# Quarter areas for the accumulators' stores and loads, and an earlier place for W's blocks in the queue

**Profiler page.** How to read it: one execution, slowest core, us unless ns; L and a number is a source line. 1 busy time by engine, 2 the same in 40 slices (tenths; PEclk the granted TensorE clock), 3 DMA queues, 4 the chain that set the end, 5 groups by cost and what they waited for, 6 DMA issues and landing times.

```text
span 2360.0 us, 28275 instructions
## 1 busy us (share of the span) xinstructions
PE 2216.1 (94%) x10208; PEld 1025.4 (43%) x10208; DVE 1565.8 (66%) x2701; ACT 905.1 (38%) x1589; POOL 966.0 (41%) x715
## 2 busy tenths in 40 slices
PE   4999999999999899979898998988989999999998
PEld 2444444444444444444343443433344444444443
DVE  4887777877777676667566565575566665655753
ACT  3777776777777676451101111011152111111110
POOL 1121211211221111264334344343458876877775
PEclk7999999999999999989999999999999999999999
DMA  4677777877777967454655646546566677677673
GB/s 126 164 180 172 175 182 171 179 180 174 180 176 173 190 149 196 134 165 125 188 169 153 207 122 182 179 133 189 168 200 189 170 212 213 175 207 201 175 224 95
DMA packets 606379, 409.76 MB, mean 174 GB/s; under 512 B 522784, under 2 KB 540192, under 8 KB 589600
## 3 DMA queue, kind: packets, MB, share of 16 engines
q1 hardware_dynamic: 601632, 391.18, 62.6%
q10 hardware_dynamic: 4608, 16.78, 2.6%
HBM read 181.41 MB, written 100.66 MB: 120 GB/s over the span
## 4 chain that ended last, share of the span: by engine, by line
PE 26%; issue 11%; DMA 9%; POOL 6%; DVE 4%; SPq 2%; ACT 1%; POOLq 0%; DVEq 0%; ACTq 0%
DMA xr<-x_scratch 7%; POOL xr L1078 3%; PE ps_a L1362 2%; PE ps_b L1364 2%; PE ps_a L1364 2%; PE ps_b L1362 2%; PE ps_b L1363 2%; PE ps_a L1363 2%; PE ps_c L1364 2%; PE ps_c L1362 2%; PE ps_c L1363 2%; DVE u32n L1264 1%; PE ps_d L1364 1%; PE ps_d L1363 1%; PE ps_d L1362 1%
## 5 line engine op out<-in xcount | busy, mean ns | idle before, releaser
L1078 POOL TENSOR_TENSOR xr<-xr,run 128x512 f32<-128x512 f32 x256 | 346.2, 1366 | 363.7 <-DVE run L1280 328.1
L1179 ACT ACTIVATE un<-u32n 128x512 f16<-128x512 f32 x192 | 115.4, 625 | 831.1 <-DVE u32n L1264 537.9
L358 POOL TENSOR_TENSOR ul<-u,uh 128x512 f16<-128x512 f32 x128 | 155.8, 1221 | 645.6 <-ACT uh L421 535.6
L753 PE MATMUL ps_s<-pt,vh 128*128 128x512 f16 x1024 | 308.6, 383 | 12.4 <-issue 12.4
L1269 DVE TENSOR_TENSOR un<-u32n,un 128x512 f16<-128x512 f32 x192 | 261.5, 1380 | 72.3 <-ACT un L1179 66.6
L440 ACT ACTIVATE pf<-ps_e,nbias,e_scale 128x512 f32<-128x512 f32 x256 | 198.9, 777 | 193.7 <-DVE nbias L584 193.7
L1362 PE MATMUL ps_a<-wc,uc 128*128 128x512 f16 x512 | 205.7, 402 | 65.8 <-DMA uc<-un 65.2
L576 DVE TENSOR_REDUCE nmax<-ps_e 128x1 f32<-128x512 f32 x256 | 175.5, 685 | 87.9 <-PE ps_e L753 87.8
L601 DVE SCALAR_TENSOR_TENSOR pn<-pf,rinv,pn 128x512 f16<-128x512 f32 x256 | 180.9, 748 | 69.6 <-ACT pn L450 68.3
L1363 PE MATMUL ps_a<-wc,uc 128*128 128x512 f16 x512 | 205.0, 400 | 0.0
L1364 PE MATMUL ps_a<-wc,uc 128*128 128x512 f16 x512 | 204.3, 399 | 0.0
(11 more groups left out here) (170 smaller groups left out, 4008.9 us busy)
## 6 DMA issues: line engine op xcount, KB each, us to landing
xb<-in_x SPq DMA_DIRECT2D x64, 512.0 KB, 5.5
x_scratch<-xb SPq DMA_DIRECT2D x64, 512.0 KB, 4.2
u32n<-x_scratch SPq DMA_DIRECT2D x32, 1024.0 KB, 8.8
xr<-x_scratch SPq DMA_DIRECT2D x32, 1024.0 KB, 10.4
acc_scratch<-xr SPq DMA_DIRECT2D x32, 1024.0 KB, 5.7
xr<-acc_scratch SPq DMA_DIRECT2D x32, 1024.0 KB, 10.4
out<-xr SPq DMA_DIRECT2D x32, 1024.0 KB, 5.1
wscan<-in_L_ffn_W ACTq DMA_DIRECT2D x32, 512.0 KB, 4.1
```

Source lines behind the costliest of these rows:

```text
L358: nc.gpsimd.tensor_tensor(ul[:, ct, cols], u32[:, ct, :], uh[:, ct, cols], ALU.subtract).then_inc(s_ul, 1)
L753: ins = nc.tensor.matmul(dst, lhs, rhs, start=first and n == 0, stop=last and n == len(ops) - 1)
L1078: nc.gpsimd.tensor_tensor(o, o, run[:, h, :], ALU.add).then_inc(s_add, 1)
L1179: nc.scalar.activation(un[:, SLOT[i], 0, :], operand(i), ACT.Copy).then_inc(s_uhi, 1)
```

**Old kernel.**

| what | us |
|---|---|
| median of 3 runs (2361.98 to 2363.13) | 2362.38 |
| the profiled execution's own time | 2361.84 |
| its span in the profile | 2360.0 |
| PE (TensorE) busy | 2216.1 (94%) |
| DVE (VectorE) busy | 1565.8 (66%) |
| POOL (GpSimd) busy | 966.0 (41%) |
| ACT (ScalarE) busy | 905.1 (38%) |

**Computes.**

```python
def reference(x, ctx_1024, g_xattn, g_ffn, ...):
    # x [16, 256, 2048], ctx_1024 [16, 256, 512]
    x = x + jnp.tanh(g_xattn[0]) * _L0_xattn_ref(_layernorm(x, axis=-1), ctx_1024, Wq, Wk, Wv, Wskip)
    x = x + jnp.tanh(g_ffn[0]) * _L0_ffn_ref(_layernorm(x, axis=-1), lora_A, lora_B, W, bias, lora_weights)
    return x

def _L0_ffn_ref(x, lora_A, lora_B, W, bias, lora_weights):   # W [2048, 2048], 8 adapters of rank 16
    h = jnp.einsum('bsd,nrd->nbsr', x, lora_A)
    coef = (SCALE * lora_weights)[:, None, None]
    lora_out = jnp.einsum('nbsr,nor->bso', h, lora_B * coef)
    base = jnp.einsum('bsd,od->bso', x, W) + bias
    return base + lora_out
```

**Change tried.** The accumulators are stored and loaded in four areas of 128 rows and 1024 columns (0.5 MB each) instead of two row halves (1 MB each), with a semaphore for each area. The order of the areas is (row half, column half) = (0,0), (1,1), (0,1), (1,0), in which they become final, and in the first pass the statistics are taken in this order too. In the first pass the first two areas are stored ahead of `turn_x`, the third behind it, and the last behind `turn_y` and the load of the rows of the job after next (`load_xh`), which has moved up ahead of it; the loads of the next job but one's areas follow. In the second pass the stores stand behind the transposes, but for the first. Before the first pass the fourth set of W's blocks is loaded ahead of `turn_x(0)`; before the second pass each block of set 5 is loaded as soon as its area is stored. One small instruction of GpSimd is left out for the first batch of the first layer.

```diff
@@ -114,14 +114,16 @@
 
         w_in = xr[:, :, :, :].rearrange("p s t d -> p s (t d)").rearrange("p s (b t d) -> p s b t d", b=4, t=4)
 
+        def load_w_part(eng, n, blk):
+            p, h, kk = n // 4, n // 2 % 2, n % 2
+            oi, ki = blk // 2, blk % 2
+            o0, d0 = 1024 * oi + CH * h, 1024 * p + CH * ki + 256 * kk
+            eng.dma_start(w_in[:, n % 2, blk, :, :], w[o0:o0 + CH, d0:d0 + 256].rearrange("(t p) d -> p t d", p=P)
+                          ).then_inc(s_wq_in[n % 2], 16)
+
         def load_w_pair(eng, n):
-            p, h, kk = n // 4, n // 2 % 2, n % 2
             for blk in range(4):
-                oi, ki = blk // 2, blk % 2
-                o0, d0 = 1024 * oi + CH * h, 1024 * p + CH * ki + 256 * kk
-                eng.dma_start(w_in[:, n % 2, blk, :, :],
-                              w[o0:o0 + CH, d0:d0 + 256].rearrange("(t p) d -> p t d", p=P)
-                              ).then_inc(s_wq_in[n % 2], 16)
+                load_w_part(eng, n, blk)
 
         def load_a_half(eng, p):
             eng.dma_start(a_half[:, :], lora_a.rearrange("n r d -> (n r) d")[:, 1024 * p:1024 * (p + 1)]
@@ -360,8 +362,8 @@
 
                     def ctx_max(b):
                         pool.wait_ge(s_cmax, b + 1)
-
-                        nc.gpsimd.tensor_tensor(idle_pool[:, :], minus_half[:, 0:1], minus_half[:, 1:2], ALU.add)
+                        if b > 0:
+                            nc.gpsimd.tensor_tensor(idle_pool[:, :], minus_half[:, 0:1], minus_half[:, 1:2], ALU.add)
                         nc.gpsimd.partition_all_reduce(cmaxa[:, :], cmax[:, :], P, RMAX).then_inc(s_cmaxa, 1)
 
                     pool.wait_ge(s_first, 1)
@@ -900,8 +902,9 @@
             s_wlo = sem("s_wlo")
             s_tlo = sem("s_tlo")
             s_xh_in = sem("s_xh_in")
-            s_acc_in = [[sem(f"s_acc_in{i}{r}") for r in range(CT)] for i in range(2)]
-            s_stored = [[sem(f"s_stored{i}{r}") for r in range(CT)] for i in range(2)]
+            s_acc_in = [[sem(f"s_acc_in{i}{r}") for r in range(4)] for i in range(2)]
+            s_stored = [[sem(f"s_stored{i}{r}") for r in range(4)] for i in range(2)]
+            AREAS = ((0, 0), (1, 1), (0, 1), (1, 0))
             s_norm = sem("s_norm")
             s_sum = sem("s_sum")
             s_uhi = sem("s_uhi")
@@ -943,23 +946,27 @@
                         sp.dma_start(u32n[:, :, :, :].rearrange("p r i c -> p r (i c)"),
                                      x1_rows[b, :, :, 1024 * p:1024 * (p + 1)]).then_inc(s_xh_in, 16)
 
-                    def load_acc(job, r):
+                    def load_acc(job, at):
                         p, b = divmod(job, B)
+                        r, oi = at
                         if job >= 2:
-                            sp.wait_ge(s_stored[job % 2][r], 16 * (job // 2))
-                        sp.dma_start(xr[:, job % 2, r, :], (acc_tiles if p else x1_tiles)[b, r, :, :]
-                                     ).then_inc(s_acc_in[job % 2][r], 16)
-
-                    def store(job, r):
+                            sp.wait_ge(s_stored[job % 2][2 * r + oi], 16 * (job // 2))
+                        cols = slice(1024 * oi, 1024 * oi + 1024)
+                        sp.dma_start(xr[:, job % 2, r, cols], (acc_tiles if p else x1_tiles)[b, r, :, cols]
+                                     ).then_inc(s_acc_in[job % 2][2 * r + oi], 16)
+
+                    def store(job, at):
                         p, b = divmod(job, B)
-                        if r == 0:
-                            sp.wait_ge(s_ev, ev_of(job, 5, 1))
+                        r, oi = at
+                        if at in ((1, 1), (1, 0)):
+                            sp.wait_ge(s_add, add_of(job, 4 if oi else 6, 1))
                         else:
-                            sp.wait_ge(s_add, add_of(job, 6, 1))
-                        if p:
+                            sp.wait_ge(s_ev, ev_of(job, 5 if oi else 1, 1))
+                        if p and r == oi:
                             sp.wait_ge(s_bias, 4 * b + 3 + r)
-                        sp.dma_start((out_tiles if p else acc_tiles)[b, r, :, :], xr[:, job % 2, r, :]
-                                     ).then_inc(s_stored[job % 2][r], 16)
+                        cols = slice(1024 * oi, 1024 * oi + 1024)
+                        sp.dma_start((out_tiles if p else acc_tiles)[b, r, :, cols], xr[:, job % 2, r, cols]
+                                     ).then_inc(s_stored[job % 2][2 * r + oi], 16)
 
                     def turn(job, ops, slots, los, done):
                         sp.wait_ge(s_ulo, NP * job + los)
@@ -979,54 +986,64 @@
                         turn(job, slice(6, 7), slice(2, 3), 6, 3)
                         turn(job, slice(4, 6), slice(0, 2), 7, 2)
 
+                    def load_w_again():
+                        for at in AREAS:
+                            sp.wait_ge(s_stored[1][2 * at[0] + at[1]], 16 * (B // 2))
+                            load_w_part(sp, 5, 2 * at[0] + at[1])
+                        for n in (6, 7):
+                            sp.wait_ge(s_unit, 8 * (n - 1))
+                            load_w_pair(sp, n)
+                        sp.wait_ge(s_unit, 8 * 7)
+                        for at in AREAS:
+                            load_acc(B, at)
+                        sp.wait_ge(s_unit, 8 * 8)
+                        sp.dma_start(biasg[:, :], bias.rearrange("(a n) -> a n", a=1).to_broadcast([P, O])
+                                     ).then_inc(s_bias_in, 16)
+
                     load_xh(0)
-                    sp.wait_ge(s_unit, 8)
-                    load_w_pair(sp, 2)
+                    for n in (2, 3):
+                        sp.wait_ge(s_unit, 8 * (n - 1))
+                        load_w_pair(sp, n)
                     turn_x(0)
-                    sp.wait_ge(s_unit, 16)
-                    load_w_pair(sp, 3)
                     turn_y(0)
                     load_xh(1)
                     sp.wait_ge(s_unit, 24)
-                    for r in range(CT):
-                        load_acc(0, r)
+                    for at in AREAS:
+                        load_acc(0, at)
                     sp.wait_ge(s_unit, 32)
                     load_a_half(sp, 1)
                     for job in range(JOBS):
+                        if job > 0:
+                            store(job - 1, AREAS[3])
                         if job == B:
-                            load_w_pair(sp, 5)
-                            sp.wait_ge(s_unit, 32 + 8)
-                            load_w_pair(sp, 6)
-                            sp.wait_ge(s_unit, 32 + 16)
-                            load_w_pair(sp, 7)
-                            sp.wait_ge(s_unit, 32 + 24)
-                            for r in range(CT):
-                                load_acc(B, r)
-                            sp.wait_ge(s_unit, 32 + 32)
-                            sp.dma_start(biasg[:, :], bias.rearrange("(a n) -> a n", a=1).to_broadcast([P, O])
-                                         ).then_inc(s_bias_in, 16)
-                        if 0 < job < JOBS - 1:
-                            load_xh(job + 1)
+                            load_w_again()
                         if job == B - 1:
-                            for r in range(CT):
-                                sp.wait_ge(s_stored[job % 2 ^ 1][r], 16 * (B // 2))
+                            for at in AREAS:
+                                sp.wait_ge(s_stored[0][2 * at[0] + at[1]], 16 * (B // 2))
                             load_w_pair(sp, 4)
                         elif job + 1 < JOBS:
-                            for r in range(CT):
-                                load_acc(job + 1, r)
-                        if job + 1 < JOBS:
+                            for at in AREAS:
+                                load_acc(job + 1, at)
+                        if job + 1 >= B:
+                            if job + 1 < JOBS:
+                                turn_x(job + 1)
+                            store(job, AREAS[0])
+                            if job + 1 < JOBS:
+                                turn_y(job + 1)
+                            if job + 2 < JOBS:
+                                load_xh(job + 2)
+                            store(job, AREAS[1])
+                            store(job, AREAS[2])
+                        else:
+                            store(job, AREAS[0])
+                            store(job, AREAS[1])
                             turn_x(job + 1)
-                            store(job, 0)
+                            store(job, AREAS[2])
                             turn_y(job + 1)
-                            store(job, 1)
-                        else:
-                            store(job, 0)
-                            store(job, 1)
-                        if job == B - 1:
-                            for r in range(CT):
```

(22 more changed lines are left out.)

**Outcome.** Change in run time: -2.6%.

The changed kernel takes 2301.05 us (median; 2300.91 to 2304.8) against 2362.33 us for the kernel before: ratio 0.9744, 95% interval 0.9727 to 0.9761, or 61 us less.

What follows compares the result with a forecast made beforehand. The accumulator loop was taken to bound the first pass. First pass 45 to 68 us, W's waits about 10, last store 1.5 and second pass nothing summed to 57 to 80, taken as 66: 2296 us, between 2265 and 2330.

Steps and rivals of the forecast that it cites:

- the loop through the accumulators: Second layer's first pass: next job's statistics read the loaded accumulator; VectorE waits 5.5 us, then TensorE 4.5 us a job.
- TensorE's gap: First pass, TensorE's wait for the transposed operand: 2 to 3 us of its 4.5 us a job gone.
- 4 us for the one megabyte saved: First pass: 2 MB instead of 3 MB up to the first statistics, 3 MB having taken about 11.5 us; 4 us less.
- VectorE's stall: First pass, VectorE's wait before the next job's statistics: to fall from 5.2 us to between 1 and 2.
- 0.8 us of clock: First pass: half to all of the 1.6 us a job lost to the lower granted TensorE clock to be regained.
- The first pass: Second layer's first pass: 3 to 4.5 us less a job, 45 to 68 us over 15 changes of job.
- W's loads: TensorE's waits for W's blocks, 15.6 us in two places, to lose about 10 us by earlier loads.
- The end: End of the kernel: the last store is half as large, gaining some 1.5 us.
- The other side: Smaller stores queued before the transposes delay them 5 us a job, loads gain 4: about 2375 us; chance of slower 0.04.

**Why the prediction was right in its sum, and where its steps missed.**

The forecast was 2296 us (2265 to 2330), a gain of 66 us; the gain was 61 us. The sum came out by two errors of opposite sign: the loop through the accumulators, described next, gave less than forecast, and an instruction that the forecast had no term for gave 11.5 us. Without that the gain would have been about 50 us (2313 us), still inside the range; that the middle of it was met is luck.

**The main cause is the first pass's loop through the accumulators.** The layer-norm statistics of the next job are taken from an accumulator area just loaded, in VectorE's order of work, and the normalised rows, their transposes and TensorE's next job hang on them. The jobs from the second to the last of the first pass took 42.7 us before and 40.0 us after, 37.9 us of the 61. That this loop bounds the first pass was read rightly: TensorE's gap behind the transposes fell from 4.5 to 2.5 us a job, and with it the share of matmuls at the lower clock (granted clock 0.94 before, 0.97 after).

**That the megabytes ahead of the first statistics set it is shown by five kernels.** The column MB is what is issued from the last store of a job to the bytes that the next statistics need: that store, the 1 MB of rows where they stand ahead, and the area or areas themselves.

| kernel | MB | issue of the loads to statistics, us (median) | us a job |
|---|---|---|---|
| rows' load put behind the areas | 1 | 6.3 | 38.1 |
| the change | 2 | 8.15 | 40.0 |
| 0.5 MB of stores held back, areas in order of rows | 2.5 | 9.1 | 41.4 |
| statistics wait for two areas | 2.5 | 9.7 | 41.5 |
| before | 3 | 10.9 | 42.7 |

(The kernel in which only that store was held back also has 2.5 MB and 9.0 us, but there VectorE waits a second time in a job, which took 43.4 us; the kernel took 2353.2 us.) Each half megabyte ahead costs some 1 to 2 us, and a microsecond later at the statistics is about one to one and a half microseconds more in the job. Both halves of the change count: holding back one early store (with the areas in the order of the rows), or letting the statistics wait for a whole megabyte, gave back 25 and 23 us (2325.9 and 2324.1 us against 2301.05). The Trainium skill (DMA: Bandwidth & Descriptors, "Queues, rings and completion order") says that on each DMA engine the descriptors are consumed in ring order; the table agrees, since a load waits out the bytes issued before it.

**The step that failed: 4 us for the one megabyte saved.** The prediction shared 11.5 us from the first issue to the landing out over 3 MB. (By the rows it cites, the statistics began 11.2 us after the issue of the rows' load.) The time from the load's issue to the statistics fell by 2.7 us only (10.9 to 8.15). Between 1 and 3 MB it grows by 2.3 us a MB; an estimate by that line leaves some 4 us that don't shrink with the size, though no kernel here has less than 1 MB. So VectorE's stall fell to 3.6 us, not to between 1 and 2, and a job gained 2.7 us, not 3 to 4.5: 1.9 us of TensorE's gap where 2 to 3 were forecast, and 0.8 us of clock where 0.8 to 1.6 were. The first pass was forecast at 45 to 68 us; the 14 jobs measured gave 37.9, and the first job took 1.6 us more.

**The step that was missing: the one GpSimd instruction left out.** The forecast had no term for it, and by the traces of the two kernels it brought 11.5 us (the stretch that it shortens differs by some 4 us between kernels in which it is the same). In the kernel before, GpSimd stood 10.1 us between the first all-reduce and this addition of one column, and 5.9 us between the addition and the next all-reduce, on which the first batch's scale and with it TensorE's first split product wait (at 30.3 us, 18.0 us without it). With the addition put back into the changed kernel the time was 2318.1 us, and TensorE's first split product came 12 us later than in the runs beside it. Without it the next limit is the small load of the gates, which ScalarE waits for until 14.8 us though the scale is ready at 12.5. The Trainium skill (GPSIMD Engine Reference, "Instruction dispatch") states that the first call to a freshly loaded kernel pays about 6 us of code loading with no instruction shown for it; the 5.9 us that the trace puts down to "issue" agree with that figure, while the 10.1 us on the way into the addition are longer. No run here shows what either pause consists of.

**W's loads: about the right size.** Forecast were 10 us from shorter waits for W's blocks, and TensorE's waits for them fell from 15.6 to 5.0 us. Before the first pass the fourth set's earlier place brought 6.5 us: the making of the blocks took 53.3 us instead of 59.8, and 59.7 with the old place put back. Before the second pass the making took 50.5 us instead of 54.2; with the blocks of set 5 loaded only after all areas are stored it took 53.1, so some 2 us of this come from loading each block as its area is stored (1.2 to 2.6, as the other kernels that load block by block took 50.5 to 51.9). With both places undone the making of the blocks took 9.0 us more than in the changed kernel. The stretch from the last job to the second pass became 5.2 us shorter in all. The remaining 1.6 us lie in the last job, in which 2.6 us of waiting for VectorE ahead of W's first block are gone and 1.0 us of busy time at a lower clock came (granted 0.96 before, 0.92 after); no run parts the causes of these.

**The end** gained 1.2 us with the second pass, where the half as large last store was forecast at 1.5; no run holds that store apart. **The other side** (the stores ahead of the transposes in the queue hold them up by 5 us) didn't happen: in both kernels the first pass's transposes are issued within 0.5 us of the last write of what they read, and land 4.3 us after their issue (median).

**What to carry to other kernels.**

In this kernel a wait for a load was a wait for the bytes issued ahead of it too. Where a small early piece of a tile is enough for the next step, cut the store and the load there, and issue what has time (here the 1 MB of rows) behind it. Don't hold a store back when the next load into its place is wanted early: here that cost 52 us instead of 25. And read every line of a diff against the start of the trace: one small operation of an engine that is 41% busy was worth a fifth of the gain, because the first step of the kernel hung on it.

**What the runs showed of the hardware that was not expected.**

- On GpSimd, a plain addition and an all-reduce that follow each other have pauses with no instruction between them: 5.8 to 6.9 us from the addition to the all-reduce (15 such pairs in the changed kernel, 91.4 us in all), 6.7 to 7.9 us from the all-reduce to GpSimd's next subtraction (the 12 of these in the changed kernel where the trace names no other wait), 10.1 and 12.5 us from the first all-reduce to the first addition in the two kernels that have them. Two all-reduces in a row had 0.1 us between them. Only the first pair was taken out here; whether the other 15 cost time no run shows.
- A 0.5 MB load with 1.5 MB issued ahead of it landed 8.1 us after its issue, with 0.5 MB ahead 6.2 us (medians): far from proportional.
- With shorter gaps TensorE lost less of its clock: in the first pass's 14 jobs the granted clock was 0.94 with gaps of 4.5 us, 0.97 with 2.5 us and 0.99 with 1.3 us a job, and the same 2352 matmuls took 535.4, 524.6 and 515.1 us of busy time.
